# A selective scan whose diagonal matrices of B move from ScalarE to DMA, and whose PSUM copies move from VectorE to ScalarE

## The edit

Each unit's diagonals are no longer written by ScalarE. Eight images of a zeroed 128 x 512 matrix are laid in DRAM at the start. For a unit, one DMA stores the 512 values of B on the image's diagonals, and a second loads the whole image (256 KB) into one of three buffers. Sync's queue issues both, two units and one unit ahead of its broadcast of C. ScalarE takes the copies of dt·u and of the group's sum out of PSUM from VectorE.

```diff
+D_BUFS, IMAGES = 3, 8
-        b_diag = [cut([TG, P]) for _ in range(2)]
+        b_diag = [cut([TG, P]) for _ in range(D_BUFS)]
+        no_b = arena[:, ARENA - TG * P:ARENA]
+        images = nc.dram_tensor("diagonals_of_b", (IMAGES, P, TG * P), FP32, kind="Internal").ap()
+        def diagonals(u):
+            return bass.AP(images.tensor, (u % IMAGES) * P * TG * P, [[TG * P + 1, P], [P, TG]])
...
         # Sync's queue, early in the kernel
+            sp.wait_ge(s_setup_v, 2)
+            for i in range(IMAGES):
+                sp.dma_start(images[i], no_b).then_inc(s_image, 16)
...
+            def store_diagonals(u):
+                g, pair, d = unit_of(u)
+                sp.dma_start(diagonals(u), bt[:, TG * g:TG * (g + 1), NS * d + PAIR * pair + 1],
+                             allow_slow_non_contiguous=True).then_inc(s_diag_st[u % D_BUFS], 16)
+            def load_diagonals(u):
+                sp.wait_ge(s_diag_st[u % D_BUFS], 16 * (u // D_BUFS + 1))
+                sp.dma_start(b_diag[u % D_BUFS].rearrange("p t c -> p (t c)"), images[u % IMAGES]).then_inc(s_diag_ld[u % D_BUFS], 16)
...
             load_c(0)
+            sp.wait_ge(s_image, 16 * IMAGES)
+            sp.wait_ge(s_bt, NG)
+            for u in range(D_BUFS):
+                store_diagonals(u)
+            sp.wait_ge(s_xi, DB * NG)
+            sp.wait_ge(s_z, DB * NG)
+            load_diagonals(0)
+            load_diagonals(1)
...
                 load_c(u)
+                if u >= 2:
+                    sp.wait_ge(s_x_ps, DB * (u - 1))
+                if u + 2 < NU:
+                    store_diagonals(u + 2)
+                if u + 1 < NU:
+                    load_diagonals(u + 1)
...
         # VectorE: keep_y and keep_dtu_t go; the start zeroes no_b
+            v.memset(no_b, 0.0).then_inc(s_setup_v, 1)
...
-                        if blk == 1 and g + 1 < NG and 6 <= r < 6 + 2 * TG:
-                            keep_dtu_t(g + 1, *divmod(r - 6, TG))
-                        if g and r == 0 and blk == 1:
-                            keep_y(g - 1)
...
-            keep_y(NG - 1)
             moments_y(NG - 1)
...
         # ScalarE
-                for t in range(TG):
-                    col = NS * d + PAIR * pair + 1
-                    last = a.activation(b_diag[u % 2][:, t, :], ident[:], ACT.Copy, scale=bt[:, TG * g + t, col:col + 1])
+            def keep_y(g):
+                act.wait_ge(s_sum, IG * (g + 1))
+                a.activation(y_all[g].rearrange("p t c -> p (t c)"), y_ps, ACT.Copy).then_inc(s_yv, 1)
+            def keep_dtu_t(g, d, t):
+                act.wait_ge(s_dtu_ps, 8 * g + TG * d + t + 1)
+                a.activation(dtu_t[g % 2][d][:, t, :], ps[:, T_BANK, 0:DI], ACT.Copy).then_inc(s_dtu_t, 1)
...
+                    if g and u % UG == 2 and blk == 1:
+                        keep_y(g - 1)
...
+                if g + 1 < NG and 6 <= r < 6 + 2 * TG:
+                    keep_dtu_t(g + 1, *divmod(r - 6, TG))
...
             act.wait_ge(s_sum, ITEMS)
             act.dma_start(w_out_sb, w_out).then_inc(s_w_out, 16)
+            keep_y(NG - 1)
...
         # TensorE
+                    pe.wait_ge(s_diag_ld[u % D_BUFS], 16 * (u // D_BUFS + 1))
-                    last = mm(ps[:, bank + 1, P * t:P * t + P], dtu_t[g % 2][d][:, t, cols], b_diag[u % 2][:, t, :], start=True, stop=True)
+                    last = mm(ps[:, bank + 1, P * t:P * t + P], dtu_t[g % 2][d][:, t, cols], b_diag[u % D_BUFS][:, t, :], start=True, stop=True)
```

More of the change, by code:

```diff
@@ L139, in build @@
         y_sq = sb("y_sq", [P, TILES])
-        ARENA = 44032
+        ARENA = 44544
         arena = sb("arena", [P, ARENA])
@@ L359, in build @@
         s_ln_y = sem("y_norm_variance_ready")
-        s_x_t = sem("x_rows_and_b_diagonals_ready")
+        s_x_t = sem("x_rows_ready")
+        s_image = sem("images_of_b_zeroed")
+        s_diag_st = [sem(f"diagonals_of_b_stored_{i}") for i in range(D_BUFS)]
+        s_diag_ld = [sem(f"diagonals_of_b_loaded_{i}") for i in range(D_BUFS)]
         s_x_ps = sem("x_in_banks")
@@ L869, in scan @@
                 v.tensor_tensor_scan(o, a, x, 0.0, ALU.mult, ALU.add).then_inc(s_scan, 1)
-            def keep_y(g):
-                dve.wait_ge(s_sum, IG * (g + 1))
-                v.tensor_copy(y_all[g].rearrange("p t c -> p (t c)"), y_ps).then_inc(s_yv, 1)
             def moments_y(g):
@@ L878, in moments_y @@
                 moments(lambda t: y_all[g][:, t, :], TG * g, TG, mv, s_ln_y)
[L880 to L884, removed]
             for g in range(NG):
@@ L1301, in scale_x @@
                     col = NS * d + PAIR * pair
-                    a.activation(x_t[u % 2][:, t, :], dtu_t[g % 2][d][:, t, :], ACT.Copy, scale=bt[:, TG * g + t, col:col + 1])
-                for t in range(TG):
-                    col = NS * d + PAIR * pair + 1
-                    last = a.activation(b_diag[u % 2][:, t, :], ident[:], ACT.Copy, scale=bt[:, TG * g + t, col:col + 1])
+                    last = a.activation(x_t[u % 2][:, t, :], dtu_t[g % 2][d][:, t, :], ACT.Copy, scale=bt[:, TG * g + t, col:col + 1])
                 last.then_inc(s_x_t, 1)
+            def keep_y(g):
[4 more added lines that the diff above has]
+                a.activation(dtu_t[g % 2][d][:, t, :], ps[:, T_BANK, 0:DI], ACT.Copy).then_inc(s_dtu_t, 1)
             def exps(u):
```

## What the kernel has to compute

```python
def step(h, xs):
    d_t, u_t, B_t, C_t = xs
    dA = jnp.exp(d_t[..., None] * A)
    h = dA * h + (d_t * u_t)[..., None] * B_t[:, None, :]
    y = jnp.einsum('bdn,bn->bd', h, C_t)
    return (h, y)
```

## Baseline

| What | Value |
| --- | --- |
| Runs, median of three | 889.51 us |
| Span of the profiled execution | 887.3 us |
| Busy over the span: TensorE, VectorE, ScalarE, GpSimd | 786.0, 721.1, 651.6, 525.6 us |
| First scan begins | 133.27 us |
| Copy of the last group's sum out of PSUM (line 874) | 606.66 to 608.41 us |
| Mean copies by VectorE in 350 to 450 us: of dt·u (line 884), of a group's sum (line 874) | 0.53 us, 1.76 us |
| DMA of C's broadcast, 512 KB each, 64 of them: median from issue to landing | 4.1 us |
| Earlier loads of 1,024 four-byte pieces (line 486), six from 74.4 to 78.8 us: median to landing | 3.4 us |

### One profiled run, no edit

The page is one execution under the profiler, slowest core; times in us unless marked ns, Lnnn a source line. Parts: engine busy times, 40 slices in busy tenths (PEclk is TensorE's granted clock), DMA queues, the critical chain, the costliest instruction groups (busy, mean ns, idle before and its releaser), DMA issues.

```text
span 887.3 us, 16729 instructions
## 1 busy us (share of the span) xinstructions
PE 786.0 (89%) x6072; PEld 707.1 (80%) x6073; DVE 721.1 (81%) x890; ACT 651.6 (73%) x1275; POOL 525.6 (59%) x339
## 2 busy tenths in 40 slices
PE   2899868899989999989999899996957999999990
PEld 0333348899989999989999899996856899999990
DVE  4786999799998999998999999999947555555554
ACT  1567999999999999999999899992422544444422
POOL 7030007899978999879999699892001444444420
PEclk9999879999999999999999999998955999999995
DMA  3123004473756555746646457376540111111106
GB/s 78 14 85 65 7 24 148 103 199 128 178 179 159 148 177 145 207 130 149 208 125 177 151 138 206 109 173 224 167 145 14 45 44 44 41 44 41 44 23 222
DMA packets 46502, 104.44 MB, mean 118 GB/s; under 512 B 16496, under 2 KB 25224, under 8 KB 46440
## 3 DMA queue, kind: packets, MB, share of 16 engines
q1 hardware_dynamic: 35784, 74.67, 25.7%
q0 software_dynamic: 8352, 27.07, 15.4%
q10 hardware_dynamic: 2304, 1.87, 0.7%
HBM read 83.78 MB, written 19.82 MB: 117 GB/s over the span
## 4 chain that ended last, share of the span: by engine, by line
PE 51%; DVE 20%; ACT 17%; POOL 5%; issue 4%; DMA 2%; ACTq 0%; DVEq 0%; POOLq 0%; SPq 0%
PE ps L1497 16%; DVE arena L869 9%; PE ps L1825 8%; PE ps L1643 8%; ACT arena L1319 6%; PE ps L1808 6%; ACT arena L1302 4%; POOL arena L621 4%; PE ps L1813 4%; ACT arena L1305 2%; PE ps L1530 2%; PE ps L1533 1%; PE ps L1742 1%; DVE stats L670 1%; ACT arena L1327 1%
## 5 line engine op out<-in xcount | busy, mean ns | idle before, releaser
L621 POOL TENSOR_TENSOR arena<-arena 128x1024 f32<-128x1024 f32 x192 | 395.3, 2285 | 120.5 <-DVE arena L869 117.1
L869 DVE TENSOR_TENSOR_SCAN arena<-arena,ps 128x1024 f32<-128x1024 f32 x192 | 426.4, 2277 | 20.7 <-PE ps L1643 18.0
L1497 PE MATMUL ps<-ident,arena 128*128 128x128 f32 (+3 forms) x2626 | 350.2, 280 | 57.5 <-DVE arena L708 16.7
L1497 PEld LDWEIGHTS ps<-ident,arena 128*128 128x128 f32 (+3 forms) x2626 | 299.6, 143 | 83.6 <-issue 26.3
L1319 ACT ACTIVATE arena<-arena,neg_a 128x510 f32<-128x510 f32 x384 | 240.9, 706 | 0.1
L625 POOL DMA_INDIRECT arena<-x_rows,arena x39 | 37.8, 970 | 155.9 <-DVE arena L1052 75.9
L1643 PE MATMUL ps<-arena,ln_in 128*128 128x128 f32 x768 | 102.7, 277 | 0.0
L1643 PE MATMUL ps<-arena 128*128 128x128 f32 x768 | 102.4, 277 | 0.0
L1643 PEld LDWEIGHTS ps<-arena,ln_in 128*128 128x128 f32 x768 | 94.6, 194 | 0.0
L1643 PEld LDWEIGHTS ps<-arena 128*128 128x128 f32 x768 | 94.2, 193 | 0.0
L1825 PE MATMUL ps<-arena,ln_in 128*128 x468 | 82.7, 327 | 0.8 <-DVE arena L1083 0.8
(11 more groups left out here) (215 smaller groups left out, 875.1 us busy)
## 6 DMA issues: line engine op xcount, KB each, us to landing
arena<-b_rows SPq DMA_DIRECT2D x64, 512.0 KB, 4.1
arena<-ws SPq DMA_DIRECT2D x16, 576.0 KB, 7.0
arena<-wf POOLq DMA_DIRECT2D x16, 576.0 KB, 8.0
arena<-hf POOLq DMA_DIRECT2D x16, 576.0 KB, 7.4
summed_first<-arena SPq DMA_DIRECT2D x8, 576.0 KB, 5.4
summed_second<-arena SPq DMA_DIRECT2D x8, 576.0 KB, 6.3
arena<-summed_second SPq DMA_DIRECT2D x8, 576.0 KB, 6.4
gates_dram<-arena SPq DMA_DIRECT2D x4, 768.0 KB, 3.5
```

The lines of the kernel that those rows point to most:

```text
L621: g_.tensor_tensor(state[i % STATES], state[i % STATES], c_bc[u % C_BUFS], ALU.mult).then_inc(s_mul, 1)
L869: v.tensor_tensor_scan(o, a, x, 0.0, ALU.mult, ALU.add).then_inc(s_scan, 1)
L1497: return mm(o, src, ident[at:at + parts, at:at + parts], start=start, stop=True, is_transpose=True, skip_group_check=True)
```

## Timing with the edit

New time over old: 0.9862, so faster.

| | Before | After |
| --- | --- | --- |
| Runs, median | 890.03 us (889.0 to 890.64, four) | 876.67 us (873.56 to 880.93, four) |
| Ratio, 95% interval | | 0.9862 (0.9842 to 0.9881) |
| Span of the profiled execution | 887.3 us | 871.8 us (its own time 873.56 us) |
| Busy over the span: TensorE, VectorE, ScalarE, GpSimd | 786.0, 721.1, 651.6, 525.6 us | 779.1, 706.2, 594.0, 524.9 us |
| DMA packets | 46,502 | 90,660 |

The changed kernel is faster by about 13 us. Its profiled execution is the fastest of its four runs, so the spans differ by 15.5 us, 2 us more than the medians do.

A forecast was written before the change was run, and what follows sets the result against it. ScalarE was taken as the scan's fullest engine, with TensorE, VectorE and GpSimd nearly as full. 889.5 us less 14 in the scan and 2 after it gives about 874 us, likely between 862 and 888; faster 0.82.

The forecast's parts named there:

- ScalarE bounds the scan and leaves the path: Scan stage: ScalarE, fullest at 462.0 of 476 us, loses 80.9 us of diagonals, gains some 18 us of copies, falls to roughly 400.
- TensorE is the next limit: Scan stage: TensorE needs 422 us for 192 blocks, about 441 us with skip products and later groups' transposes.
- four engines are nearly equally full: Scan stage: the 63 us don't all come through; TensorE about 441 us, VectorE's scans 426.4, GpSimd 425.0.
- 14 us gained in the scan: Scan stage, from 133 to about 604 us: put at 457 us instead of 471.
- Near 2 us from the last copy: After the scan: the last PSUM copy (1.75 us) leaves VectorE's queue between two normalisations, gaining near 2 us.
- The added DMA is hidden: Each unit: 256 KB of loads and 512 four-byte stores on a DMA share of 0.58; over one unit's lead should suffice.
- The feared way to a slower kernel: Every unit: small stores and loads delay diagonals or C; 0.4 us lost a unit makes about 900 us; slower 0.12.
- The start holds: Before the first scan: first diagonals land about when first multiplied, before that scan's decay and dt are ready.
- VectorE's relief: Scan stage: VectorE loses some 18 us of PSUM copies to ScalarE; its scans alone fill 426.4 us.

## Afterwards

### Why the prediction was right, and which terms were off

The kernel went from 890.0 to 876.7 us where 874 us was forecast within 862 to 888. The main cause of the gain is that ScalarE, the fullest engine of the scan, was relieved of writing 256 diagonal matrices: with that alone the scan stage (first to last scan's start) falls from 466.6 to 459.3 us and the kernel takes 882.9 us instead of 889.2. The move of the 24 copies of dt·u from VectorE as well brings the stage to 454.7 us, and the move of the sums leaves it there, at 455.0.

- **ScalarE bounds the scan and leaves the path: right in the main.** It was forecast to fall from 462 to roughly 400 us of work, and in the 458 us of the changed kernel's scan it is busy for 398.9 us. On the chain of waits over the scan its lines, as far as the view lists them, fall from 25.8% to 3.1%. It was the fullest engine and not the only limit, as TensorE's lines held 39.8% of that chain already before. More work on ScalarE costs time too: with all the copies put on it but its diagonals left there, the kernel took 911.9 us, 22.7 us more than before, most of it because the copies of three groups' sums came late in its queue. With the copies of dt·u alone put on it, 11.8 us of work, the scan stage grew by 5.3 us although VectorE was freed of them. Part of ScalarE's lateness goes by way of GpSimd, whose queue waited 5.3 us for weights that ScalarE scales in the kernel before, 12.0 and 12.3 us in these two runs, and not at all in the changed kernel.
- **TensorE is the next limit: right, with little room behind it.** About 441 us of work were forecast, and in the same 458 us it is busy for 443.1. With half of its output transposes left out, 84 us of its work, the kernel took 866.9 us: the scan shortened by 10 us, and GpSimd stood on the chain. So the forecast that four engines are nearly equally full, and that only a part of ScalarE's relief (81 us of diagonals less some 18 us of copies) comes through, holds.
- **14 us gained in the scan: too much by 2.4 us.** The stage after was put at 457 us, and from the first scan's start to the last one's end it is 457.3 us. What was mis-sized is the stage before: 471 us was read from a last scan at about 604 us, but it ends at 602.2 us, so the stage was 468.9 us and the gain is 11.6 us. The 16 us from TensorE's 441 us up to the 457 us were set without a sum, so that the stage after was met so closely is luck in part. In the changed kernel TensorE stands idle for 14.2 us between the first scan's start and the last one's, 8.2 us of it for ScalarE's copies of three groups' sums.
- **Near 2 us from the last copy: about 1 us.** The copy of the last group's sum ends 6.2 us after the last scan's end in the kernel before and 5.25 us in the changed one. These two values come again with the sums back on VectorE (6.2 us) and with the diagonals loaded for the first three units only (5.25 us). What follows the copy differs by more, with the same instructions: TensorE's 12 transposes right behind it take 1.53 us in the changed kernel and 2.82 us with the diagonals loaded for three units only, where TensorE's granted clock from the last scan's end to ScalarE's first work on their result was 1.00 and 0.82. From the last scan's end to the end of the span the profiled executions take 285.1 us before, 282.0 after, 285.1 with the diagonals loaded for three units only and 287.6 with the sums back on VectorE, at granted clocks of 0.88, 0.89, 0.87 and 0.86, means over both of TensorE's levels (1.2 and 2.4 GHz). So most of the 3.1 us by which the changed kernel's profiled execution is shorter there is not the copy.
- **The added DMA is hidden: right.** A lead of over one unit was expected to suffice for the stores and loads. The DMA share over the scan is 0.77, and 0.60 when 61 of the 64 pairs of transfers are left out, but the time without them is 876.5 us, the same. The feared way to a slower kernel, C or diagonals late in every unit, did not come: the broadcast of C lands after 4.9 us instead of 4.1, and no engine is seen waiting for it. The Trainium skill, page "DMA: Bandwidth & Descriptors", section "Rules for kernel authors", warns that a non-contiguous last dimension becomes one descriptor per element; the packets agree, as 34,944 of the 44,158 that the change adds are under 512 bytes and its 64 stores have 32,768 elements, but the time does not suffer here. The Trainium skill, page "SBUF — State Buffer", section "SBUF: two separate sides", says that engine ports and DMA ports cannot contend with each other, and the equal scan stages (455.0 and 455.3 us) at DMA shares of 0.77 and 0.60 agree.
- **The start holds: right.** The first diagonals were to land about when they are first multiplied. TensorE waits 2.4 us for them, until 128.1 us, but VectorE is at other work until 132.5 us and the first scan follows at once, where it began at 133.3 us before.
- **VectorE's relief had no term of its own.** The forecast counted VectorE among the bounds and took ScalarE's relief for the gain. Of the 11.6 us, 4.3 us need VectorE's copies moved as well, and moving those of dt·u brings all of it. With ScalarE alone relieved, VectorE's idle time between the first scan's start and the last one's falls from 22.3 to 15.6 us, and VectorE is then about as full as TensorE, 442 against 443 us busy from 132 to 590 us. With its copies gone too it is busy for 13.2 us less but idle for 24.6 us, as it waits longer for TensorE and, 7.2 us in all, for ScalarE's copies of the sums; so a third of its relief comes through. What VectorE's copies cost while ScalarE was still full is not shown, as every run that freed VectorE there loaded ScalarE.

The two halves of the change don't add. Diagonals alone take the scan stage down by 7.3 us, copies alone take it up by 22.3 us, and both together take it down by 11.6 us. The copies pay only on a ScalarE that has been relieved first.

What stays open is half of the 2 us between the changed kernel and the one with its sums on VectorE (878.7 us). Their scans take the same time and the earlier end of the last copy explains about 1 us; the rest is not told apart from the spread behind the scan, and why the granted clock differs there is not shown.

### What to carry to other kernels

When four engines are nearly full, price the relief of the fullest by the distance to the next one and not by the time taken off it: here 63 us off ScalarE, with VectorE's copies moved, gave 12 us in the scan. Do not read the gain from one engine's idle time: VectorE's rose from 22.3 to 24.6 us while the scan stage fell by 11.6. Before giving work to an engine, see whether it runs ahead or behind: an ordered queue that is late turned a copy of 1.4 us into 8 us of idle time for two others when ScalarE took the copies without being relieved. A DMA that has a lead of more than one unit can replace engine work even in small pieces, as long as the DMA engines have room (here a share of 0.77) and the trace shows no waits for it.

### What the runs showed of the hardware

ScalarE is the faster engine for both forms of copy out of PSUM in this kernel. The copies of dt·u (16 of the 24; the other eight have the same medians) and then of the sums, each before on VectorE and after on ScalarE (shortest, median and longest in ns):

```profile
L884 DVE COPY arena<-ps x16: 530/531/533, 184.9 to 470.2; 128x384 f32<-128x384 f32 x16
```

```profile
L1336 ACT ACTIVATE arena<-ps x16: 461/490/491, 174.3 to 456.4; 128x384 f32<-128x384 f32 x16
```

```profile
L874 DVE COPY arena<-ps x4: 1750/1757/1758, 255.1 to 606.7; 128x1536 f32<-128x1536 f32 x4
```

```profile
L1331 ACT ACTIVATE arena<-ps x4: 1427/1427/1452, 251.9 to 593.6; 128x1536 f32<-128x1536 f32 x4
```

A copy of 384 columns takes 531 ns on VectorE and 490 ns on ScalarE; one of 1,536 takes 1,757 and 1,427 ns. The Trainium skill, page "VectorE: DVE Perf Modes", section "The TRN2 errata — SBUF-src ops pay a fixed extra latency per instruction", gives 120 cycles plus one a column at 0.96 GHz for VectorE and 172 plus one a column at 1.2 GHz for ScalarE from PSUM; my estimates from these are 525 and 463 ns, and 1,725 and 1,423 ns. The trace agrees within 2%, but for ScalarE's short copy, whose median is 6% longer and whose shortest is 461 ns.

Stores of 512 four-byte pieces into DRAM, one a unit, land in 3.2 us at the median. The change adds 44,158 packets with them, the loads and the zeroed images; with 40,993 of these left out the kernel took 876.5 us against 876.7.
